# A graph layer on eight cores: the last unit's second half goes by quarters of 128 columns

## The chip, the cores and the metric

The kernel runs on the eight cores of one Trainium2 chip. Each core computes 1,024 of the 8,192 rows of the output, with no exchange between cores. The time is that of the slowest core, in microseconds (us) of the device: 164.72 us before the change, the median of three runs (164.64 to 164.78).

## The reference

`x` has 8,192 rows of 128 features and `adj` is 8192 x 8192, with positive entries at its edges and zeros elsewhere. What is computed:

```
pos = adj > 0;  neg = adj < 0
node = [pos @ x, neg @ x] @ node_weight + node_bias
edge = (adj @ x) @ edge_weight + edge_bias
out  = layernorm(x + relu(node) + edge)      # over the 128 features, no scale or shift
```

## The kernel before

**Tiles and units.** A core's 1,024 rows are two blocks of 512. `adj` is stored transposed, so that its rows lie along the columns of a product: one unit is 2,048 contracted nodes (four tiles of 128 on each of 128 partitions, `TILES` = 4) by the 512 rows of a block, 1 MB. Units are counted by `g`, 0 to `ALL` - 1 = 31, and `work_order` (line 49) says which block and unit `g` is; block 1, called `LAST`, comes last.

**One unit.** ScalarE rounds the unit to the type `fp32r` (`adj_hi`, line 348) and adds up its negatives (line 339); VectorE makes the mask of positive entries (line 410) and the remainder `adj_lo` (line 417). `x` is split in the same way into `x_hi` and `x_lo`. TensorE then makes two products per tile into `mask_ps` (`times_mask`, line 564) and three into `edge_ps` (`times_adj`, line 571): hi by hi, lo by hi, hi by lo. The tile of `x` is the stationary operand and is loaded for every product; the columns that stream are the block's rows.

**A block's end.** The sums of a block, 128 features by 512 rows, go out of PSUM and are the stationary operand of one more product per group of 128 rows (`project`, line 583) with the weights, in plain f32; each such product shows as two records. Then come bias, relu, `x`, the batch statistics, the square root on ScalarE (`sqrt_var`, line 353), the reciprocal (`invert_std`, line 461), the normalising (`rows_of`, line 466) and the store. For block 0 all this lies beside later units.

**The last three units.** For block 1 `times_adj` is split by rows: the first half of the columns (row groups 0 and 1, 256 columns) of all three units is finished first, into `edge_ps[LAST]` (`first_half`, line 630), and signals `half_done`. ScalarE evicts it into `edge_support` (line 351, called at 383), with what the other units left there for groups 2 and 3. TensorE goes on with the second half of the three units (`second_half`, line 634) in another bank, `rest_ps` = `edge_ps[0]`, and inserts `total_ps` (line 648), which gives a flag on negative entries, and `project_edge(2)`, the projection of groups 0 and 1, behind the first of the three. While the second half runs, VectorE finishes groups 0 and 1.

**The end.** After the last product VectorE adds `rest_ps` and `edge_support` for groups 2 and 3 into `rest_support` (line 525); TensorE meanwhile brings the sum of all other terms into PSUM with an identity product (`add_sum`, line 598) and then adds the projection onto it (`project_rest`, line 602), in the bank `rest_out_ps[s]` of each group. VectorE takes statistics of both groups (line 529), aggregates both (line 458), ScalarE takes one root for both, VectorE one reciprocal, and `rows_of` writes each group, which is then stored: group 2 from the queue of SyncE, group 3 from that of ScalarE (line 388). `rounds` (line 249) lists these stores.

**Order.** All order is written by hand: each engine runs its own list, and semaphores join them. If the flag finds negative entries, a further pass runs, which these inputs don't need.

Of the kernel before, what the change touches and what calls it, by code (L numbers as in the profile page):

```python
# [26 lines left out]
ALU = mybir.AluOpType  # L27
# [4 lines left out]
P = 128  # L32
# [32 lines left out]
def adj_resnorm(nc, adj, x, params, out):  # L65
# [40 lines left out]
    with ExitStack() as stack:  # L106
# [42 lines left out]
        w_pos_sb, w_neg_sb, w_edge_sb, b_node_sb, b_edge_sb = (params_sb[:, n] for n in range(5))  # L149

        total_ps = mask_ps[0][0:1, 0:1]
        rest_ps = edge_ps[0]

        rest_out_ps = {s: bank[:, 0:F] for s, bank in zip(range(HALF, SUBS), (mask_ps[LAST], mask_ps[0]))}
        neg_ps = mask_ps[0]
# [16 lines left out]
        split_used = semaphore("split_used")  # L172
        mask_evicted = semaphore("mask_evicted")
        half_done = semaphore("half_done")
        identity_cleared = semaphore("identity_cleared")
        identity_set = semaphore("identity_set")
        edge_evicted = semaphore("edge_evicted")
# [151 lines left out]
        @block.scalar  # L329
        def _(act):  # L330
            def round_x(n):
                wait_x(act, n)
                act.activation(x_hi[:, slice(*x_pieces[n])], x_raw(n), ACT.Copy).then_inc(x_hi_ready, 1)  # L333

            def add_up_negatives(g):
                if g >= 2:

                    act.wait_ge(negatives_added, g - 1)
                act.activation(relu_out[:, g % 2], raw[:, g % RAW_RING], ACT.Relu, scale=NEG_SCALE,  # L339
                               accum_out=neg_sums[:, g:g + 1]).then_inc(negatives_added, 1)  # L340

            def round_adj(g, i):
                span = cols(*pieces(g)[i])
                wait_unit(act, g, i)
                if g >= SPLIT_RING:

                    act.wait_ge(split_used, through(g - SPLIT_RING))
                act.activation(adj_hi[:, g % SPLIT_RING, span], raw[:, g % RAW_RING, span], ACT.Copy).then_inc(hi_ready, 1)  # L348

            def evict_edge(b):  # L350
                act.activation(edge_support[:], edge_ps[b][:], ACT.Copy).then_inc(edge_evicted, 1)  # L351

            def sqrt_var(s0, s1, nth):
                act.wait_ge(moments_ready, nth)
                act.activation(std[:, s0:s1], mean_var[:, s0:s1, 1], ACT.Sqrt, bias=eps_sb[:]).then_inc(std_ready, 1)  # L355


            act.dma_start(raw[:, 0, cols(*pieces(0)[0])], adj_source(0, 0)).then_inc(head_loaded[0], 16)
            act.wait_ge(constants_set, 2)
            act.activation(std[:, 0:1], eps_sb[:], ACT.Sqrt)  # L360
            for g in range(ALL):
                if g == FIRST_DONE + EVICT_AT:

                    act.wait_ge(split_used, through(FIRST_DONE - 1))
                    evict_edge(0)
                if g == FIRST_DONE + SQRT_AT:
                    sqrt_var(0, SUBS, 1)
                for i in range(len(pieces(g))):
                    if g == 0:
                        for n in x_due(g, i):  # L370
                            round_x(n)
                    round_adj(g, i)
                    if g > 0:
                        for n in x_due(g, i):
                            round_x(n)

                if g >= NEG_LAG:
                    add_up_negatives(g - NEG_LAG)
            for g in range(ALL - NEG_LAG, ALL):
                add_up_negatives(g)  # L380

            act.wait_ge(half_done, 1)
            evict_edge(LAST)
            sqrt_var(0, HALF, 2)
            sqrt_var(HALF, SUBS, 3)
            b, s0, s1 = rounds[-1]
            act.wait_ge(normed_ready, len(rounds))
            act.dma_start(out[b, :, s0 * F:s1 * F], normed[:, s0:s1].rearrange("p s f -> p (s f)")).then_inc(stored, 16)


            act.wait_ge(flag_ready, 1)
            with act.If(act.value_load(none_negative[0:1, 0:1]) == 0):
                for n, (_, s0, s1) in enumerate(again):
                    sqrt_var(s0, s1, 3 + n + 1)

        @block.vector
        def _(dve):
# [120 lines left out]
            dve.wait_ge(stored, 16)  # L518
            normalise(0, HALF)

            dve.wait_ge(half_done, 2)
            dve.wait_ge(edge_evicted, 2)
            for s in range(HALF, SUBS):
                span = slice(s * P, (s + 1) * P)
                dve.tensor_tensor(rest_support[:, span], rest_ps[:, span], edge_support[:, span], ALU.add).then_inc(
                    rest_evicted, 1)
            for s in range(HALF, SUBS):
                dve.wait_ge(edge_projected, 3 + s - HALF)
                dve.bn_stats(stats[:, s], rest_out_ps[s])  # L529
            aggregate(HALF, SUBS)  # L530
            invert_std(HALF, SUBS, 3)
            for s in range(HALF, SUBS):
                rows_of(s, rest_out_ps[s]).then_inc(normed_ready, 1)


# [1 line left out]
            with dve.If(dve.value_load(none_negative[0:1, 0:1]) == 0):  # L537
                for k in range(ALL):
                    g = ALL + k
                    b = k // UNITS  # L540
                    dve.wait_ge(raw_loaded[g % RAW_RING], arrivals(g))

                    dve.wait_ge(mask_used, through(g - MASK_RING))
                    dve.tensor_scalar(mask[:, g % MASK_RING], raw[:, g % RAW_RING], 0.0, None,
                                      ALU.is_lt).then_inc(mask_ready, 1)
                    if k % UNITS == UNITS - 1:

                        dve.wait_ge(mask_used, through(g))
                        dve.tensor_copy(mask_support[:], neg_ps[:]).then_inc(mask_evicted, 1)
                        add_node(b, BLOCKS + b + 1)  # L550
                        dve.wait_ge(node_added, BLOCKS + b + 1)
                        if b == LAST:
                            dve.wait_ge(edge_projected, len(rounds) + 1)
                        add_edge(b)
                        dve.wait_ge(edge_added, BLOCKS + b + 1)
                        mean_and_var(0, SUBS)
                        invert_std(0, SUBS, 3 + b + 1)

                        dve.wait_ge(stored, 16 * (len(rounds) + b))
                        normalise(0, SUBS)  # L560

        @block.tensor
        def _(pe):
# [78 lines left out]
            first_half(ALL - 2)  # L642
            project_node(LAST)
            first_half(ALL - 1, last=True).then_inc(half_done, 1)
            second_half(ALL - 3, first=True)
            pe.wait_ge(constants_set, 2)
            pe.wait_ge(summed_up, 1)
            pe.matmul(total_ps, neg_total[:], ones[:], start=True, stop=True).then_inc(total_ready, 1)
            project_edge(2)
            second_half(ALL - 2)  # L650
            second_half(ALL - 1, last=True).then_inc(half_done, 1)

            pe.wait_ge(identity_set, 1)
            pe.wait_ge(node_added, BLOCKS)

            pe.wait_ge(flag_ready, 1)
            for s in range(HALF, SUBS):
                add_sum(s)
            for s in range(HALF, SUBS):
                project_rest(s, s - HALF + 1)  # L660


            pe.wait_ge(flag_ready, 1)
# [60 lines left out]
```

## Time and profile before

| | |
|---|---|
| median of three runs | 164.72 us |
| the profiled execution | 164.52 us |
| its span, slowest core | 162.7 us (cores: 162.0 to 162.7) |
| TensorE busy | 157.0 us, 96% |
| VectorE busy | 133.7 us, 82% |
| ScalarE busy | 133.3 us, 82% |

All durations of rows are from the profiled execution, and its own time stands beside its span: 1.8 us lie around the span. "PE" is TensorE's matmuls, "PEld" its weight loads, "DVE" VectorE, "ACT" ScalarE, "SPq" and "ACTq" the queues that issue DMAs. A PE record of a product goes on until its result is modelled to be in PSUM, so records overlap: the pace of products is read from the distance of their starts. Where several instructions of a line are merged, "x4" gives their number.

### The profile page before, as it was taken

What the parts mean: (1) busy time and instruction counts of PE and PEld (TensorE: products, weight loads), DVE (VectorE), ACT (ScalarE), POOL (GpSimd) and SP (SyncE); (2) the same over time, 40 slices, a digit from 0 to 9 for tenths busy, and PEclk for the clock granted to TensorE, in tenths of its full rate; (3) what the DMA queues carried; (4) which work ended last, traced back from release to release, by engine and by line L of the source; (5) the groups of instructions that cost most, each with busy time, mean ns of one, the idle gap of its engine ahead of it and who ended that gap; (6) DMA issues with size and microseconds to landing.
All of it is one profiled execution on the core that took longest, in us unless ns stands there. A gap on an engine that the chain in (4) does not pass through costs nothing.

```text
span 162.7 us, 1964 instructions; the slowest of 8 cores (162.0 to 162.7 us)
## 1 busy us (share of the span) xinstructions
PE 157.0 (96%) x728; PEld 127.7 (78%) x728; DVE 133.7 (82%) x133; ACT 133.3 (82%) x122; POOL 0.8 (0%) x8
## 2 busy tenths in 40 slices
PE   7999999999999999999999999999999999999990
PEld 2568688878888888888888888888888888889990
DVE  0689989898899999999999987798777979984363
ACT  4475999999899999999999999889889099997100
POOL 1000000000000000000000000000000000000000
PEclk9999999999999999999999999999999999999999
DMA  5999999999889999999899777667666523500011
GB/s 122 203 314 315 358 337 308 306 306 320 260 230 329 305 311 305 332 318 338 294 364 290 264 264 246 248 246 258 252 258 222 197 109 109 213 0 0 0 36 38
DMA packets 8075, 38.75 MB, mean 238 GB/s; under 512 B 896, under 2 KB 1536, under 8 KB 4608
## 3 DMA queue, kind: packets, MB, share of 16 engines
q1 hardware_dynamic: 7776, 38.28, 72.2%
q10 hardware_dynamic: 288, 0.33, 0.7%
q8 instruction: 7, 0.11, 0.3%
q14 instruction: 4, 0.03, 0.1%
HBM read 38.08 MB, written 0.52 MB: 237 GB/s over the span
## 4 chain that ended last, share of the span: by engine, by line
PE 86%; DMA 6%; SPq 3%; DVE 2%; ACT 1%; issue 0%; DVEq 0%
PE edge_ps L578 17%; PE edge_ps L580 17%; PE edge_ps L579 17%; PE mask_ps L567 16%; PE mask_ps L568 16%; DMA raw<-adj 6%; SPq L278 2%; PE node_out_ps L586 1%; PE edge_out_ps L586 1%; SPq L257 1%; DVE adj_lo L417 1%; ACT adj_hi L348 1%; DVE normed L467 0%; DVE stats L529 0%; PE mask_ps L600 0%
## 5 line engine op out<-in xcount | busy, mean ns | idle before, releaser
L417 DVE TENSOR_TENSOR adj_lo<-raw,adj_hi 128x2048 fp32r<-128x2048 f32 (+2 forms) x41 | 74.7, 1821 | 7.3 <-ACT adj_hi L348 6.9
L348 ACT ACTIVATE adj_hi<-raw 128x2048 fp32r<-128x2048 f32 (+2 forms) x41 | 62.8, 1536 | 9.1 <-DMA raw<-adj 5.9
L339 ACT ACTIVATE relu_out<-raw 128x2048 bf16<-128x2048 f32 x32 | 60.6, 1894 | 0.0
L578 PE MATMUL edge_ps<-adj_hi,x_hi 128*128 128x512 f32 (+1 forms) x140 | 52.6, 376 | 0.5 <-DVE adj_lo L417 0.4
L580 PE MATMUL edge_ps<-adj_hi,x_lo 128*128 128x512 f32 (+1 forms) x140 | 52.0, 371 | 0.0
L579 PE MATMUL edge_ps<-adj_lo,x_hi 128*128 128x512 f32 (+1 forms) x140 | 52.0, 371 | 0.0
L567 PE MATMUL mask_ps<-mask,x_hi 128*128 128x512 f32 x128 | 50.2, 393 | 0.0
L568 PE MATMUL mask_ps<-mask,x_lo 128*128 128x512 f32 x128 | 49.9, 390 | 0.0
L410 DVE TENSOR_SCALAR mask<-raw 128x2048 fp32r<-128x2048 f32 (+2 forms) x41 | 40.5, 989 | 7.8 <-PE mask_ps L568 7.0
L578 PEld LDWEIGHTS edge_ps<-adj_hi,x_hi 128*128 128x128 f32 x140 | 26.4, 188 | 6.8 <-DVE adj_lo L417 2.4
L580 PEld LDWEIGHTS edge_ps<-adj_hi,x_lo 128*128 128x128 f32 x140 | 26.4, 188 | 4.6
L579 PEld LDWEIGHTS edge_ps<-adj_lo,x_hi 128*128 128x128 f32 x140 | 26.4, 188 | 4.5
L567 PEld LDWEIGHTS mask_ps<-mask,x_hi 128*128 128x128 f32 x128 | 24.0, 188 | 5.4 <-issue 0.4
L568 PEld LDWEIGHTS mask_ps<-mask,x_lo 128*128 128x128 f32 x128 | 24.0, 188 | 4.9
L355 ACT ACTIVATE std<-mean_var,eps_sb 128x2 f32<-128x2 f32 (+1 forms) x3 | 0.9, 296 | 10.5 <-DVE mean_var L458 10.5
L402 DVE TENSOR_TENSOR x_lo<-x_stage,x_hi 128x1024 fp32r<-128x1024 f32 x7 | 8.5, 1220 | 0.0
L333 ACT ACTIVATE x_hi<-x_stage 128x1024 fp32r<-128x1024 f32 x7 | 7.3, 1046 | 0.0
L611 PE MATMUL mask_ps<-warm 128*128 128x512 bf16 x14 | 5.5, 576 | 1.2 <-DVE warm L475 1.2
L339 ACT ACTIVATION_READ_ACCUMULATOR relu_out<-raw 128x1 f32 x32 | 6.0, 187 | 0.0
L611 PEld LDWEIGHTS mask_ps<-warm 128*128 128x128 bf16 x14 | 1.8, 138 | 4.3 <-issue 3.0
L402 DVE TENSOR_TENSOR x_lo<-x_own,x_hi 128x128 fp32r<-128x128 f32 (+2 forms) x3 | 1.5, 512 | 3.7 <-ACT x_hi L333 3.7
L351 ACT ACTIVATE edge_support<-edge_ps 128x512 f32<-128x512 f32 x2 | 1.2, 598 | 3.7 <-PE edge_ps L580 3.7
(37 smaller groups left out, 27.4 us busy)
## 6 DMA issues: line engine op xcount, KB each, us to landing
raw<-adj SPq DMA_DIRECT2D x27, 1024.0 KB, 6.9
x_stage<-x SPq DMA_DIRECT2D x7, 512.0 KB, 8.8
raw<-adj SPq DMA_DIRECT2D x6, 512.0 KB, 11.5
raw<-adj SPq DMA_DIRECT2D x7, 256.0 KB, 7.4
params_sb<-params SPq DMA_DIRECT2D x1, 320.0 KB, 8.6
raw<-adj ACTq DMA_DIRECT2D x1, 256.0 KB, 3.4
x_own<-x SPq DMA_DIRECT2D x1, 256.0 KB, 8.2
out<-normed SPq DMA_DIRECT2D x1, 256.0 KB, 2.1
```

Of the source, the lines that this page charges most:

```text
L333: act.activation(x_hi[:, slice(*x_pieces[n])], x_raw(n), ACT.Copy).then_inc(x_hi_ready, 1)
L339: act.activation(relu_out[:, g % 2], raw[:, g % RAW_RING], ACT.Relu, scale=NEG_SCALE, accum_out=neg_sums[:, g:g + 1]).then_inc(negatives_a ...
L348: act.activation(adj_hi[:, g % SPLIT_RING, span], raw[:, g % RAW_RING, span], ACT.Copy).then_inc(hi_ready, 1)
L402: dve.tensor_tensor(x_lo[:, span], x_raw(n), x_hi[:, span].bitcast(F32), ALU.subtract).then_inc(x_lo_ready, 1)
L410: dve.tensor_scalar(mask[:, g % MASK_RING, span], raw[:, g % RAW_RING, span], 0.0, None, ALU.is_gt).then_inc(mask_ready, 1)
L417: dve.tensor_tensor(adj_lo[:, g % SPLIT_RING, span], raw[:, g % RAW_RING, span], adj_hi[:, g % SPLIT_RING, span].bitcast(F32), ALU.subtrac ...
L567: pe.matmul(into[:], x_tile(x_hi, u, t), mask_unit[:, cols(t, t + 1)], start=first, stop=False)
L568: mm = pe.matmul(into[:], x_tile(x_lo, u, t), mask_unit[:, cols(t, t + 1)], start=False, stop=last)
L578: pe.matmul(into[:, rows], x_tile(x_hi, u, t), hi, start=first and t == t0, stop=False)
L579: pe.matmul(into[:, rows], x_tile(x_hi, u, t), lo, start=False, stop=False)
L580: mm = pe.matmul(into[:, rows], x_tile(x_lo, u, t), hi, start=False, stop=last and t == t1 - 1)
L611: pe.matmul(mask_ps[LAST][:], warm[:, 0:P], warm[:], start=True, stop=True)
```

## The change

A quarter is a group of 128 rows. Group 2 ("third") stays in `rest_ps`; group 3 ("fourth") of the last unit alone gets a bank of its own, `last_ps` = `edge_ps[LAST]`, which the eviction has freed. TensorE now runs: three of four tiles of the second half of unit `ALL - 3`; the flag and `project_edge(2)`; the fourth tile; unit `ALL - 2` as before, with 256 columns; the last unit's third quarter (12 products of 128 columns); two of four tiles of its fourth quarter (6 products); `add_sum` and `project_rest` of the third; the other two tiles of the fourth quarter (6 products); `add_sum` and `project_rest` of the fourth. VectorE sums the third, adds what `rest_ps` holds for the fourth onto `edge_support` (signal `sums_carried`), takes the third's statistics, sums the fourth, aggregates the third, takes the fourth's statistics, aggregates them, and then, for each group in turn, the reciprocal and `rows_of`. ScalarE takes two roots of one group each.

```diff
@@ names @@
-        rest_ps = edge_ps[0]
+        rest_ps, last_ps = edge_ps[0], edge_ps[LAST]
+        sums_carried = semaphore("sums_carried")
@@ scalar @@
-            sqrt_var(HALF, SUBS, 3)
+            for s in range(HALF, SUBS):
+                sqrt_var(s, s + 1, 3 + s - HALF)
@@ vector @@
+            third, fourth = slice(HALF * P, (HALF + 1) * P), slice((HALF + 1) * P, COLS)
             dve.wait_ge(half_done, 2)
             dve.wait_ge(edge_evicted, 2)
+            dve.tensor_tensor(rest_support[:, third], rest_ps[:, third], edge_support[:, third], ALU.add).then_inc(
+                rest_evicted, 1)
+            dve.tensor_tensor(edge_support[:, fourth], edge_support[:, fourth], rest_ps[:, fourth], ALU.add).then_inc(
+                sums_carried, 1)
+            dve.wait_ge(edge_projected, 3)
+            dve.bn_stats(stats[:, HALF], rest_out_ps[HALF])
+            dve.wait_ge(half_done, 3)
+            dve.wait_ge(sums_carried, 1)
+            dve.tensor_tensor(rest_support[:, fourth], last_ps[:, fourth], edge_support[:, fourth], ALU.add).then_inc(
+                rest_evicted, 1)
+            aggregate(HALF, HALF + 1)
+            dve.wait_ge(edge_projected, 4)
+            dve.bn_stats(stats[:, HALF + 1], rest_out_ps[HALF + 1])
+            aggregate(HALF + 1, SUBS)
             for s in range(HALF, SUBS):
-                span = slice(s * P, (s + 1) * P)
-                dve.tensor_tensor(rest_support[:, span], rest_ps[:, span], edge_support[:, span], ALU.add).then_inc(
-                    rest_evicted, 1)
-            for s in range(HALF, SUBS):
-                dve.wait_ge(edge_projected, 3 + s - HALF)
-                dve.bn_stats(stats[:, s], rest_out_ps[s])
-            aggregate(HALF, SUBS)
-            invert_std(HALF, SUBS, 3)
-            for s in range(HALF, SUBS):
+                invert_std(s, s + 1, 3 + s - HALF)
                 rows_of(s, rest_out_ps[s]).then_inc(normed_ready, 1)
@@ tensor @@
-            second_half(ALL - 3, first=True)
+            MOST, MID, NEXT = TILES - 1, TILES // 2, HALF + 1
+            times_adj(rest_ps, ALL - 3, 0, MOST, HALF, SUBS, first=True)
             pe.wait_ge(constants_set, 2)
             pe.wait_ge(summed_up, 1)
             pe.matmul(total_ps, neg_total[:], ones[:], start=True, stop=True).then_inc(total_ready, 1)
             project_edge(2)
-            second_half(ALL - 2)
-            second_half(ALL - 1, last=True).then_inc(half_done, 1)
+            times_adj(rest_ps, ALL - 3, MOST, TILES, HALF, SUBS)
+            times_adj(rest_ps, ALL - 2, 0, TILES, HALF, SUBS)
+            times_adj(rest_ps, ALL - 1, 0, TILES, HALF, NEXT, last=True).then_inc(half_done, 1)
+            times_adj(last_ps, ALL - 1, 0, MID, NEXT, SUBS, first=True)
             pe.wait_ge(identity_set, 1)
             pe.wait_ge(node_added, BLOCKS)
+            add_sum(HALF)
+            project_rest(HALF, 1)
+            times_adj(last_ps, ALL - 1, MID, TILES, NEXT, SUBS, last=True).then_inc(half_done, 1)
             pe.wait_ge(flag_ready, 1)
-            for s in range(HALF, SUBS):
-                add_sum(s)
-            for s in range(HALF, SUBS):
-                project_rest(s, s - HALF + 1)
+            add_sum(NEXT)
+            project_rest(NEXT, 2)
```

## Rows read from the trace of the kernel before

**Rows 1.** The page's first part: engine, busy us, share of the span, instructions.

```profile
PE 157.0 (96%) x728; PEld 127.7 (78%) x728; DVE 133.7 (82%) x133; ACT 133.3 (82%) x122; POOL 0.8 (0%) x8
```

**Rows 2.** The chain of waits, its end: start us, us, what.

```profile
157.62 0.44 PE mask_ps L600 x4
158.06 0.44 PE mask_ps L605 x2
158.53 0.52 DVE stats L529 x2
...
159.12 0.26 DVE mean_var L458 x2
...
160.49 0.17 DVE normed L467
```

**Rows 3.** The timeline of PE: start us, us, engine, line, operation, out<-in, form, count.

```profile
147.27 0.39 PE L567 MATMUL mask_ps<-mask,x_hi 128*128 128x512 f32 x1
147.50 0.39 PE L568 MATMUL mask_ps<-mask,x_lo 128*128 128x512 f32 x1
...
156.02 0.28 PE L578 MATMUL edge_ps<-adj_hi,x_hi 128*128 128x256 f32 x1
...
157.34 0.28 PE L580 MATMUL edge_ps<-adj_hi,x_lo 128*128 128x256 f32 x1
```

**Rows 4.** The timeline of DVE, last 6 us; in brackets idle before, and releaser.

```profile
156.68 0.60 DVE L467 TENSOR_SCALAR normed<-summed,mean_var,rstd 128x128 f32<-128x128 f32 x2
157.66 0.29 DVE L525 TENSOR_TENSOR rest_support<-edge_ps,edge_support 128x128 f32<-128x128 f32 x1 [0.37 <-PE edge_ps L580]
158.53 0.30 DVE L529 BATCH_NORM_STATS2 stats<-mask_ps 128x6 f32<-128x128 f32 x1 [0.38 <-PE mask_ps L605]
159.12 0.18 DVE L458 BATCH_NORM_AGGREGATE mean_var<-stats 128x2 f32<-128x6 f32 x1
159.73 0.17 DVE L463 RECIPROCAL rstd<-std 128x2 f32<-128x2 f32 x1 [0.36 <-ACT std L355]
159.93 0.41 DVE L467 TENSOR_SCALAR normed<-mask_ps,mean_var,rstd 128x128 f32<-128x128 f32 x1
160.26 0.40 DVE L467 TENSOR_SCALAR normed<-mask_ps,mean_var,rstd 128x128 f32<-128x128 f32 x1
```

**Rows 5.** The timeline of ACT and its DMA queue, last 11 us.

```profile
152.58 0.60 ACT L351 ACTIVATE edge_support<-edge_ps 128x512 f32<-128x512 f32 x1 [3.00 <-PE edge_ps L580]
159.40 0.29 ACT L355 ACTIVATE std<-mean_var,eps_sb 128x2 f32<-128x2 f32 x1 [2.96 <-DVE mean_var L458]
160.69 0.36 ACTq L388 DMA_DIRECT2D out<-normed  x1
```

**Rows 6.** Busy time by stretch: stretch, us, engines, PEclk, DMA share, GB/s.

```profile
156.00:158.00 2.00, 2.00 (x18) 1.87 (x17) 1.23 (x7) 0.30 (x1) 0.00 (x0) 1.00 0.00 0
```

**Rows 7.** The timeline of PE: the last projections, first and last record of four.

```profile
158.00 0.38 PE L605 MATMUL mask_ps<-params_sb,rest_support 128*128 128x128 f32 x1
...
158.44 0.28 PE L605 MATMUL mask_ps<-params_sb,rest_support 128*128 128x128 f32 x1
```

**Rows 8.** The timeline of PEld: weight loads whose product had to wait for them.

```profile
150.84 0.19 PEld L578 LDWEIGHTS edge_ps<-adj_hi,x_hi 128*128 128x128 f32 x1
150.95 0.19 PEld L579 LDWEIGHTS edge_ps<-adj_lo,x_hi 128*128 128x128 f32 x1
...
158.00 0.19 PEld L605 LDWEIGHTS mask_ps<-params_sb,rest_support 128*128 128x128 f32 x1
158.11 0.30 PEld L605 LDWEIGHTS mask_ps<-params_sb,rest_support 128*128 128x128 f32 x2
```

**Rows 9.** The timeline of PE around `project_edge(2)`: products before and behind it.

```profile
153.34 0.28 PE L580 MATMUL edge_ps<-adj_hi,x_lo 128*128 128x256 f32 x1
...
154.50 0.36 PE L578 MATMUL edge_ps<-adj_hi,x_hi 128*128 128x256 f32 x1
154.70 0.28 PE L579 MATMUL edge_ps<-adj_lo,x_hi 128*128 128x256 f32 x1
```

More of the change, by code:

```diff
@@ L393, in _ @@
                 for n, (_, s0, s1) in enumerate(again):
-                    sqrt_var(s0, s1, 3 + n + 1)
+                    sqrt_var(s0, s1, len(rounds) + n + 1)
         @block.vector
@@ L556, in _ @@
                         mean_and_var(0, SUBS)
-                        invert_std(0, SUBS, 3 + b + 1)
+                        invert_std(0, SUBS, len(rounds) + b + 1)
                         dve.wait_ge(stored, 16 * (len(rounds) + b))
```

## The prediction, made before the change was run

> **What bounds the kernel now.** I read the busy shares of the engines first: TensorE is busy 96% of the span [rows 1]. That share says only that the long loop belongs to TensorE; the change lies behind the loop, so I went to the chain of waits at its end. There the reader is to see one strand: products of `edge_ps` on TensorE until the identity products follow them, the last projections, then the batch statistics on VectorE, and two rows of `normed` as the last compute work [rows 2]. Two queries of the timeline say how long each part is. TensorE's last stage, the second half of the last unit, is 12 products of 256 columns from 156.02 to 157.34, and the last record ends at 157.34 + 0.28 = 157.62 [rows 3]. From there the tail to the end of the last `normed` (160.26 + 0.40 = 160.66) is 3.04 us [rows 4], and the last store is issued at 160.69 [rows 5], 2.0 us before the span ends at 162.7. TensorE's granted clock is 1.00 in this stretch [rows 6], its upper level of 2.4 GHz; TensorE does not pause in it after the change either, so I let the clock alone.
>
> **What one TensorE product costs at each width.** Everything hangs on this. Products of 512 columns start 0.23 us apart; those of 256 start (157.34 - 156.02) / 11 = 0.120 us apart [rows 3]. The trace has no rounded-f32 product (`fp32r`) of 128 columns, which is what the change brings 24 of. Every product loads its own 128x128 weights, a record of 0.19 us. What a load really occupies shows where it isn't hidden: the projection that waits for VectorE has its load at 158.00, the next load starts 0.11 us later, and its first matmul record takes 0.38 instead of the 0.28 of the last one of its line, 0.10 more [rows 7, 8]. After the projections of the node part, with the load of the first `edge_ps` product exposed, the next load again starts 0.11 behind (150.84, 150.95) [rows 8]. So one load occupies about 0.11 us, and today it fits just under a product of 256 columns. For 128 columns three prices stand:
> - 0.067 us if only the columns count: the line through 0.23 at 512 and 0.12 at 256 falls by 0.053 for 128 columns fewer. That is the lower end.
> - 0.11 us if the load sets the pace.
> - 0.22 us if such a narrow product costs what a plain f32 product of 128 columns does: two records 0.11 apart (four records of two projections start from 158.00 to 158.44, the first 0.10 late) [rows 7]. That is the upper end.
> I take 0.11, the row of the same load of the same size, and keep both ends.
>
> The Trainium skill, "TensorE: Matmul & The Clock Gate", section "Back-to-back issue gap", gives a warm gap of columns / 2.4 plus 2.5 ns, some 56 ns at 128 columns, and by it 24 products would take an estimated 1.34 us. Its section "LDWEIGHTS (loading the stationary operand)" gives columns / 1.2, some 107 ns for 128, and by that they would take 2.57 us. The exposed loads here, 0.10 to 0.11 us, agree with the second; for the first no product below 256 columns speaks.
>
> **The change part by part, by the clock of the trace.**
>
> 1. *Order ahead of the last unit.* Three of the twelve 256-column products of unit `ALL-3` go behind `total_ps` and `project_edge(2)`. The products are the same, so the last unit starts at 156.02 as before. The projection of the first half starts 3 x 0.12 = 0.36 earlier. Its wait is for ScalarE's eviction, 152.58 + 0.60 = 153.18 [rows 5], while the ninth product starts at 153.34 [rows 9]: still no stall. The first half's chain on VectorE then ends at 156.92 instead of 156.68 + 0.60 = 157.28 [rows 4]. This gains nothing by itself, only room for step 3.
>
> 2. *Twelve products of 256 columns become 24 of 128.* 24 x 0.11 = 2.64 against 12 x 0.12 = 1.44: +1.20. At the ends 24 x 0.067 = 1.61 (+0.17) and 24 x 0.22 = 5.28 (+3.84).
>
> 3. *The third group is summed and projected in between.* Its twelve products start from 156.02 to 156.02 + 11 x 0.11 = 157.23 and end, with a record of some 0.22 (0.28 less half of a 0.11 stream), at 157.45. VectorE (free at 156.92) starts the sum at 157.49, ends it 0.29 later at 157.78 [rows 4], and TensorE may project from 157.83. TensorE meanwhile has six products of the fourth group (to 158.00) and `add_sum`, two records of 0.11 (to 158.22), so the added wait costs nothing, with 0.39 to spare. All last products queue behind that waiting instruction; at 0.067 the same sum puts TensorE there 0.05 us or so late at most. The four records of `add_sum` and projection, 4 x 0.11 = 0.44, used to run after the last product, the first two under VectorE's sum; now they stand before the last six: +0.44. The return to `fp32r` costs 154.70 - 154.50 = 0.20 instead of 0.12 today [rows 9]; with loads setting the pace it is part of 0.11 per load, at 0.067 it is +0.1.
>
> 4. *The last product.* Six more loads bring its start to 158.99 and its end to 159.21: 157.62 + 1.20 + 0.44 - 0.06 for the shorter record, within rounding.
>
> 5. *VectorE's queue in between.* The second sum (`rest_ps` onto `edge_support`, `fourth`) goes right behind the first and is done by 158.0. Then VectorE waits for the third projection (158.22 to 158.61), with the fourth's sum queued behind it; `bn_stats` of the third takes 158.65 to 158.95, before the last product ends at 159.21. `aggregate` of the third and its `sqrt` on ScalarE, idle there for 2.96 us [rows 5], lie beside the fourth's projection. Cost 0.
>
> 6. *The tail after the last product.* Now 3.04. After: 0.04 to VectorE, sum 0.29, 0.05 to the load, 0.53 from the load to `bn_stats` (158.00 to 158.53), one `bn_stats` 0.30 instead of two in 0.52, 0.07 to one `bn_aggr` of 0.18 instead of two in 0.25: 1.46. Then ScalarE's `sqrt` is back after 0.03 + 0.29 + 0.04, at 1.82 [rows 2, 4, 5]. But the loop puts the third's reciprocal (0.17) and its `normed` (0.20 behind that, 0.33 pitch) ahead, so the fourth's reciprocal starts at 1.46 + 0.20 + 0.33 = 1.99, its `normed` 0.20 later and ends at 2.60. The tail loses 0.44. The two stores at the end stay as they are; the third's, on SP's queue, is issued 0.5 instead of 0.3 us ahead of the last, and the SP queue holds nothing else by then. I count 0 for it and give it 0.1 either way.
>
> Sum: +1.20 + 0.44 - 0.06 - 0.44 = +1.14 us. The profiled execution took 164.52 us (span 162.7 and 1.8 around it), the median of the runs 164.72, 0.20 above. So 164.52 becomes 165.66, and the median 165.86: 165.9.
>
> **The rivals.**
> - *Columns alone.* At 0.067 a product, steps 2 and 3 give +0.17 + 0.44 + 0.1, the record is 0.06 shorter and the tail 0.44 less: +0.21, that is 164.9. For it: 512 and 256 columns lie on one line. Against it: both are at or above the 0.11 of a load, so the line doesn't say what happens below.
> - *The plain f32 price.* At 0.22, +3.84 + 0.44 - 0.44 = +3.8, that is 168.6. For it: the only 128-column f32 products in the trace cost this. Against it: they are two records each, of another operand type, and 512 columns of `fp32r` take no more than one record of 0.23.
> - *Not slower, by the tail.* If a quarter costs half of a half or less, the middle projection (0.44) is repaid by the tail (0.44) and what is left goes by the pace: the sum crosses zero at about 0.058 us a product, and at 0.05 it would be 24 x 0.017 = 0.4 less than the first rival: 164.5. It needs loads that hide below 0.06, though today's show 0.10 to 0.11 when exposed.
> - *The wait takes over.* The middle projection waits for the third's sum and holds the last products. Its price is zero above 0.07 a product and under 0.1 below; it only adds to the first rival.
>
> **How the numbers follow.** Load-bound pace, 165.9 (own range 165.4 to 166.4: pace 0.095 to 0.125, and 0.1 for the stores): 0.60. Plain f32 price or on the way to it: 0.18. Columns alone: 0.13. Not slower by the tail: 0.09. All four contain the wait. The range is from 164.9, the bound at 0.067, to 168.7, the bound at 0.22; the unknown price makes it this wide. What a measurement of this kernel can tell from no change is about 0.2%, 0.33 us. Slower: 0.60 + 0.18 + 0.03 of the third = 0.81. Same: 0.10 + 0.06 = 0.16. Faster: 0.03.
>
> **What would show it.** In the changed profile the 24 products and their weight loads start 0.11 apart (load-bound), 0.07 (columns) or 0.22 (f32 price); the last unit starts near 156.0; the middle projection has no idle time of TensorE ahead of it; the last product ends near 159.2; from there to the last `normed` 2.6 us. The prediction falls if the starts are at either other pace, or if TensorE stands at the middle projection although the third's sum is done, or if the tail is not shorter by about 0.4.

## The result

The changed kernel takes 166.25 us (median of 6 runs, 166.08 to 166.69) against 164.75 us for the kernel before beside it (6 runs): ratio 1.0087, 95% interval 1.0068 to 1.0106, that is +1.43 us (1.12 to 1.75). It is slower, as forecast, 0.35 us above the predicted 165.9 and inside the likeliest case's own range.

The profiled execution of the changed kernel took 166.69 us, the longest of its runs, with a span of 164.7 us. Its page begins like that of before [rows 1]:

```profile
PE 158.4 (96%) x740; PEld 129.0 (78%) x740; DVE 133.6 (81%) x135; ACT 133.5 (81%) x123; POOL 0.8 (0%) x8
```

Nothing in these shares tells what happened. The timeline of TensorE in the last stage does (lines 587 to 589 are the products of `times_adj`, 609 is `add_sum`, 614 `project_rest`); it answers [rows 3, 7]:

```profile
156.46 0.28 PE L589 MATMUL edge_ps<-adj_hi,x_lo 128*128 128x256 f32 x1
156.58 0.22 PE L587 MATMUL edge_ps<-adj_hi,x_hi 128*128 128x128 f32 x1
156.64 0.28 PE L588 MATMUL edge_ps<-adj_lo,x_hi 128*128 128x128 f32 x1
156.76 0.27 PE L589 MATMUL edge_ps<-adj_hi,x_lo 128*128 128x128 f32 x1
156.87 0.27 PE L587 MATMUL edge_ps<-adj_hi,x_hi 128*128 128x128 f32 x1
...
158.43 0.27 PE L589 MATMUL edge_ps<-adj_hi,x_lo 128*128 128x128 f32 x1
158.54 0.44 PE L609 MATMUL mask_ps<-summed,identity 128*128 128x128 f32 x2
158.82 0.39 PE L614 MATMUL mask_ps<-params_sb,rest_support 128*128 128x128 f32 x2
158.96 0.31 PE L587 MATMUL edge_ps<-adj_hi,x_hi 128*128 128x128 f32 x1
159.10 0.28 PE L588 MATMUL edge_ps<-adj_lo,x_hi 128*128 128x128 f32 x1
...
159.55 0.28 PE L589 MATMUL edge_ps<-adj_hi,x_lo 128*128 128x128 f32 x1
```

The reader is to see the starts. From the second narrow product (156.64) to the eighteenth (158.43) they lie 1.79 / 16 = 0.112 us apart, hardly less than the 0.120 of products twice as wide. Only the first narrow one is followed after 0.06: its load lay under a wide product. From the second on the loads set the distance: in the timeline of the loads they start at 156.59, 156.70 and 156.81, and the records that had to wait for one are 0.06 longer (0.28 against 0.22). Projection and identity product stand between 158.54 and 158.96 with no wait ahead of them.

The chain of waits of the changed kernel from there (start, us, what; "issue" is waiting for nothing that the profile shows), to be laid beside [rows 2]:

```profile
159.71 0.13 PE edge_ps L589
159.84 0.02 issue
159.86 0.30 DVE rest_support L534
160.16 0.04 issue
160.21 0.50 PE mask_ps L614 x2
160.71 0.02 issue
160.73 0.30 DVE stats L538
...
161.10 0.18 DVE mean_var L460
161.29 0.06 DVE rstd L465
...
161.37 0.41 DVE normed L469
161.78 0.08 DVE rstd L465
...
161.89 0.41 DVE normed L469
```

Of the fourth group only the sum, projection, statistics and aggregate are left on it, and behind them stand the reciprocal and `normed` of both groups; the last `normed` ends 2.47 us after the last product, against 3.04 before.

Two anchors make kernels comparable to 0.01 us, since the start of the last stage moves by more than that from core to core: the start of VectorE's first operation on the node sums (`add_node` of the last block), and the end of the last `normed`. All eight cores of an execution agree on the distance within 0.01 to 0.04, `half_columns` apart. The table gives it with three more lengths, read from the timelines of all cores: the stretch from the first product of the last unit's second half (in `two_tiles` and `one_tile`, its first narrow one) to the last `normed`, the mean over the cores from the issue of the last store to the end of the span (with spans to 0.001 us; the 2.24 and 2.10 in two of the expectations below come from spans to 0.1), and how far a run's time lies above its longest span (a mean where there are several runs).

| kernel | node sums to last normed | stretch | last store to end of span | above the span |
|---|---|---|---|---|
| before | 9.51 | 4.65 | 2.08 | 1.80 |
| change | 10.58 | 5.72 | 2.22 | 2.03 |
| `half_columns` | 10.55 (five cores) | 5.68 | 2.21 | 1.99 |
| `half_load_b` | 9.58 | 4.72 | 2.32 | 2.00 |
| `no_middle` | 10.34 | 5.48 | 2.19 | 2.04 |
| `flag_back` | 10.58 | 5.71 | 2.30 | 2.07 |
| `two_tiles` | 10.00 | 4.41 | 2.30 | 2.01 |
| `one_tile` | 9.46 | 3.52 | 2.41 | 2.03 |
| `joint_tail` | 11.27 | 6.40 | 2.02 | 1.91 |
| `wide_split` | 9.72 | 4.85 | 1.98 | 1.80 |
| `one_semaphore` | 9.51 | 4.65 | 2.08 | 1.78 |
| `long_code` | 9.51 | 4.65 | 2.07 | 1.82 |
| change, no branch | 10.58 | 5.71 | 1.99 | 2.00 |
| before, no branch | 9.51 | 4.65 | 1.99 | 1.80 |

So the 1.43 us are +1.07 between the anchors, +0.13 behind the last store's issue and +0.23 around the span. That this adds up to 1.43 is in part luck: the second term is a mean over the cores of one execution, while the time goes by the slowest core, and ahead of the first anchor the two profiled executions differ by 0.17 on the mean of the cores, with single cores anywhere from 150.3 to 151.7 us.

### The profile page after: what moved, and what is told of

Same layout as the page of the kernel before. It is cut to its first block, busy times and chain, and to the rows that moved or that the text cites. A ratio compares the mean times of both kernels' runs of the same rounds, so it can differ in the third digit from the quotient of the medians.

```text
span 164.7 us, 1993 instructions; the slowest of 8 cores (163.1 to 164.7 us)
## 1 busy us (share of the span) xinstructions
PE 158.4 (96%) x740; PEld 129.0 (78%) x740; DVE 133.6 (81%) x135; ACT 133.5 (81%) x123; POOL 0.8 (0%) x8
## 4 chain that ended last, share of the span: by engine, by line
PE 81%; DMA 8%; SPq 4%; issue 2%; DVE 2%; ACT 1%; DVEq 0%; ACTq 0%
PE edge_ps L587 16%; PE edge_ps L588 16%; PE edge_ps L589 16%; PE mask_ps L577 15%; PE mask_ps L576 15%; DMA x_stage<-x 8%; SPq L279 3%; PE node_out_ps L595 1%; SPq L258 1%; PE edge_out_ps L595 1%; DVE adj_lo L419 1%; ACT adj_hi L349 1%; DVE normed L469 0%; PE mask_ps L614 0%; ACT relu_out L340 0%
## 5 line engine op out<-in xcount | busy, mean ns | idle before, releaser
L587 PE MATMUL edge_ps<-adj_hi,x_hi 128*128 128x512 f32 (+2 forms) x144 | 53.6, 372 | 0.6 <-DVE adj_lo L419 0.4
L588 PE MATMUL edge_ps<-adj_lo,x_hi 128*128 128x512 f32 (+2 forms) x144 | 53.0, 368 | 0.0
L589 PE MATMUL edge_ps<-adj_hi,x_lo 128*128 128x512 f32 (+2 forms) x144 | 53.0, 368 | 0.0
L587 PEld LDWEIGHTS edge_ps<-adj_hi,x_hi 128*128 128x128 f32 x144 | 27.1, 188 | 6.7 <-DVE adj_lo L419 2.2
L589 PEld LDWEIGHTS edge_ps<-adj_hi,x_lo 128*128 128x128 f32 x144 | 27.1, 188 | 4.6
L588 PEld LDWEIGHTS edge_ps<-adj_lo,x_hi 128*128 128x128 f32 x144 | 27.1, 189 | 4.5
L356 ACT ACTIVATE std<-mean_var,eps_sb 128x1 f32<-128x1 f32 (+2 forms) x4 | 1.2, 296 | 11.5 <-DVE mean_var L460 11.5
```

The lines of the kernel that those rows point to most:

```text
L587: pe.matmul(into[:, rows], x_tile(x_hi, u, t), hi, start=first and t == t0, stop=False)
L588: pe.matmul(into[:, rows], x_tile(x_hi, u, t), lo, start=False, stop=False)
L589: mm = pe.matmul(into[:, rows], x_tile(x_lo, u, t), hi, start=False, stop=last and t == t1 - 1)
```

## The experiments

**What sets the pace of the narrow products.** Two kernels change one size each in the 24 products of the last unit.

`half_load_b`, half the weights in 21 of the 24 products. Three load all 128: the last one into `rest_ps` and the first and last into `last_ps` (the expectation counts two of these). `half_load`, with half the weights in all 24, gave no time.

```diff
   the first of three products; the other two likewise:
-  pe.matmul(into[:, rows], x_tile(x_hi, u, t), hi, ...)
+  pe.matmul(into[0:P // 2, rows], x_tile(x_hi, u, t)[:, 0:P // 2], hi, ...)
```

> 22 of the 24 products of 128 columns load only the first 64 columns of their x tile (the first and the last product of a bank load all 128), so half of the features lack most of the last unit in row groups 2 and 3. Theory, the weight load sets the pace: a load of 64 columns occupies about 0.055 us, then the columns count, and the products start 0.065 to 0.075 apart; the stretch from the first product of the last unit's second half to the end of the last normed falls from 5.72 to about 4.8. Rival, a narrow product costs 0.11 whatever it loads: pace 0.11, stretch 5.72.

The timeline of TensorE in `half_load_b`:

```profile
156.90 0.22 PE L602 MATMUL edge_ps<-adj_hi,x_hi 128*64 128x128 f32 x1
156.96 0.22 PE L603 MATMUL edge_ps<-adj_lo,x_hi 128*64 128x128 f32 x1
...
157.49 0.22 PE L603 MATMUL edge_ps<-adj_lo,x_hi 128*64 128x128 f32 x1
157.55 0.27 PE L605 MATMUL edge_ps<-adj_hi,x_lo 128*128 128x128 f32 x1
157.66 0.27 PE L600 MATMUL edge_ps<-adj_hi,x_hi 128*128 128x128 f32 x1
157.77 0.22 PE L603 MATMUL edge_ps<-adj_lo,x_hi 128*64 128x128 f32 x1
```

With 64 columns of weights the same 128 streamed columns start (157.49 - 156.90) / 10 = 0.059 us apart, and at the two products that load all 128 the distance goes back to 0.11 (157.55 to 157.66 to 157.77). The stretch fell to 4.72, a little below the expected 4.8.

`half_columns`, half the streamed columns:

```diff
-  rows = slice(s0 * P, s1 * P)
+  rows = slice(s0 * P, s0 * P + P // 2)
```

> The 24 products stream 64 columns of their quarter and load the full 128x128 weights, so half the rows of groups 2 and 3 get no share of the last unit. Theory, the load sets the pace: the products still start 0.11 us apart and the stretch stays at 5.7 (records shorter by 0.03). Rival, a price per column (below 256 columns a column costs twice what it costs above): pace 0.06, stretch about 4.6.

```profile
156.88 0.20 PE L598 MATMUL edge_ps<-adj_hi,x_hi 128*128 128x64 f32 x1
156.91 0.28 PE L599 MATMUL edge_ps<-adj_lo,x_hi 128*128 128x64 f32 x1
157.02 0.28 PE L600 MATMUL edge_ps<-adj_hi,x_lo 128*128 128x64 f32 x1
157.13 0.28 PE L598 MATMUL edge_ps<-adj_hi,x_hi 128*128 128x64 f32 x1
```

In this timeline of `half_columns` 64 columns cost the same 0.11 as 128, and the stretch is 5.68. The two runs leave one reading: each product costs the longer of its load and its stream. The load of 128 columns occupies 0.112 us, and below 256 streamed columns it is the longer one. The first pair of the narrow products (0.06 at 128 columns, 0.03 at 64) shows what the stream alone would cost. At 64 columns of weights load and stream cost nearly the same, so the 0.059 bounds both and doesn't tell them apart. The Trainium skill, "TensorE: Matmul & The Clock Gate", section "LDWEIGHTS (loading the stationary operand)", has loads at columns / 1.2, 107 ns for 128 and 53 for 64; the 0.112 agrees with it within 5%, and the 0.059 is no less than the 53. Its gap of columns / 2.4 plus 2.5 ns (section "Back-to-back issue gap"), 56 ns at 128, is given there for single products, without their loads. It agrees with the 0.06 of the pair whose load was hidden and with no other narrow product of full weights; the prediction had set it beside a stream in which each product has its load.

**What a tile by quarters costs.** `two_tiles` keeps the first two tiles of the last unit wide:

```diff
-  times_adj(rest_ps, ALL - 1, 0, TILES, HALF, NEXT, last=True).then_inc(half_done, 1)
-  times_adj(last_ps, ALL - 1, 0, MID, NEXT, SUBS, first=True)
+  times_adj(rest_ps, ALL - 1, 0, MID, HALF, SUBS)
+  times_adj(rest_ps, ALL - 1, MID, TILES, HALF, NEXT, last=True).then_inc(half_done, 1)
+  times_adj(last_ps, ALL - 1, MID, MOST, NEXT, SUBS, first=True)
   ...
-  times_adj(last_ps, ALL - 1, MID, TILES, NEXT, SUBS, last=True).then_inc(half_done, 1)
+  times_adj(last_ps, ALL - 1, MOST, TILES, NEXT, SUBS, last=True).then_inc(half_done, 1)
```

> Only the last two of the last unit's four tiles go by quarters (12 narrow products), the first two with 256 columns; the middle projection stays, behind the first three of the fourth's six products. Theory, each tile by quarters costs 6 x 0.112 - 3 x 0.12 = 0.31: node sums of VectorE to the end of the last normed (9.51 us before, 10.58 after the change) falls by 0.62 to 9.96, with no wait at the middle projection. Rival, with six products less the middle projection comes before the third's sum is in: TensorE waits there and it stays above 10.1.

Measured 10.00 between the anchors: 0.58 less than the change for two tiles, 0.29 a tile, where 0.31 was worked out. At that price all four tiles make up 1.16 of the change.

**The middle projection.** `no_middle` puts it behind the last product, and lets VectorE sum the fourth ahead of the third's statistics:

```diff
-  add_sum(HALF); project_rest(HALF, 1)
   times_adj(last_ps, ALL - 1, MID, TILES, NEXT, SUBS, last=True).then_inc(half_done, 1)
+  add_sum(HALF); project_rest(HALF, 1)
```

> All 24 narrow products run in one go; the third group's identity product and projection stand behind them, and VectorE sums the fourth before it takes the third's statistics. Theory, the middle projection costs its 0.44 us on the path and the tail gives back little for it when it stands behind: the last product ends 0.44 earlier, TensorE then reaches the fourth's projection about 0.1 late, the stretch falls from 5.72 to about 5.35 and the time by 0.3 to 0.4 us. Rival, the middle projection is free because the tail needs it early: stretch 5.7 to 6.0, time the same or worse.

The last product ended 0.45 us earlier behind the node sums (7.66 against 8.11), as expected, but between the anchors only 0.24 remained of the 0.37 forecast (10.34). Time: 1.0069 (1.0037 to 1.0102) of the kernel before, too near the change's 1.0087 to tell the two apart. The timeline of VectorE shows where the missing 0.13 is:

```profile
160.23 0.29 DVE L532 TENSOR_TENSOR rest_support<-edge_ps,edge_support 128x128 f32<-128x128 f32 x1 [0.86 <-PE edge_ps L589]
160.73 0.30 DVE L535 BATCH_NORM_STATS2 stats<-mask_ps 128x6 f32<-128x128 f32 x1 [0.20 <-PE mask_ps L614]
161.10 0.18 DVE L460 BATCH_NORM_AGGREGATE mean_var<-stats 128x2 f32<-128x6 f32 x1
161.20 0.27 DVE L538 BATCH_NORM_STATS2 stats<-mask_ps 128x6 f32<-128x128 f32 x1
161.66 0.18 DVE L460 BATCH_NORM_AGGREGATE mean_var<-stats 128x2 f32<-128x6 f32 x1 [0.20 <-issue]
```

The last aggregate stands 0.20 us idle for nothing that the profile shows. Elsewhere 0.07 go by between statistics and aggregate (160.73 + 0.30 = 161.03 to 161.10 in the change), so 0.12 to 0.16, by core, is too much. Less that, all eight cores are at 10.20, 0.38 below the change, as forecast. The projection thus costs its 0.45 on TensorE, and the tail gives only some 0.07 of it back.

**The order ahead of the last unit.** `flag_back` undoes it:

```diff
-  times_adj(rest_ps, ALL - 3, 0, MOST, HALF, SUBS, first=True)
+  times_adj(rest_ps, ALL - 3, 0, TILES, HALF, SUBS, first=True)
   ...
-  times_adj(rest_ps, ALL - 3, MOST, TILES, HALF, SUBS)
```

> The flag and the projection of groups 0 and 1 go back behind all twelve products of the second half of the third last unit; the rest is the change. Theory, that move is worth nothing: VectorE is free 0.59 us before the third's sum is due and needs 0.36 of it; stretch 5.72. Rival, the first half's chain then runs into the third's sum: it starts late and the stretch grows by 0.1 to 0.3.

10.58, unchanged. VectorE's idle time ahead of the third's sum fell by 0.36, from 0.59 to 0.23, in this timeline of `flag_back`, and was still not used up:

```profile
157.41 0.60 DVE L469 TENSOR_SCALAR normed<-summed,mean_var,rstd 128x128 f32<-128x128 f32 x2
158.24 0.29 DVE L526 TENSOR_TENSOR rest_support<-edge_ps,edge_support 128x128 f32<-128x128 f32 x1 [0.23 <-PE edge_ps L589]
```

**The split end.** `joint_tail` is the change with the end as before; `wide_split` is the kernel before with the split end.

```diff
   joint_tail, VectorE (ScalarE takes one root for both):
-  aggregate(HALF, HALF + 1); ...; aggregate(HALF + 1, SUBS)
-  for s in range(HALF, SUBS): invert_std(s, s + 1, 3 + s - HALF); rows_of(s, ...)
+  aggregate(HALF, SUBS); invert_std(HALF, SUBS, 3)
+  for s in range(HALF, SUBS): rows_of(s, ...)
   wide_split, VectorE (ScalarE takes a root for each):
   for s in range(HALF, SUBS):
       dve.bn_stats(stats[:, s], rest_out_ps[s])
+      aggregate(s, s + 1)
-  aggregate(HALF, SUBS); invert_std(HALF, SUBS, 3)
   for s in range(HALF, SUBS):
+      invert_std(s, s + 1, 3 + s - HALF)
       rows_of(s, ...)
```

> The change with the end as before: both groups aggregated together, one root, one reciprocal, then both normed. Theory, by the rows of the changed kernel: one more bn_aggr 0.07, and the third's normed no longer lies beside the last root, 0.3; the stretch grows from 5.72 to about 6.05, node sums to last normed from 10.58 to 10.9. Rival, the split end is worth nothing because the third's reciprocal and normed delay the fourth's: 5.7. Also looked at: what lies above the longest span (1.80 before, 2.03 in all kernels of the change so far); 1.8 here would put it on the split end, 2.03 on something else.

> The kernel before, TensorE's list untouched, with the split end alone: statistics, aggregate, root, reciprocal and normed for each group by itself. Theory: with both sums complete at the same moment the split end gains nothing, the third's aggregate stands ahead of the fourth's statistics; node sums to last normed 9.45 to 9.6 (9.51 before). Rival, it is the split end and not the early third that shortened the tail: 9.1 to 9.3. Above the longest span: 1.8 if TensorE's list is what added 0.23, 2.03 if the split end did.

`joint_tail` grew to 11.27 where 10.9 was expected, and `wide_split` to 9.72 where 9.45 to 9.6 was. Both have the idle time without a releaser again, in the timelines of VectorE first of `joint_tail`, then of `wide_split`:

```profile
160.52 0.18 DVE L459 BATCH_NORM_AGGREGATE mean_var<-stats 128x2 f32<-128x6 f32 x1
160.92 0.18 DVE L459 BATCH_NORM_AGGREGATE mean_var<-stats 128x2 f32<-128x6 f32 x1 [0.22 <-issue]
```

```profile
160.25 0.16 DVE L464 RECIPROCAL rstd<-std 128x1 f32<-128x1 f32 x1 [0.22 <-issue]
```

The idle time understates the delay, as such records otherwise overlap. Two aggregates start 0.07 apart in the kernel before (two in 0.25), here 0.40: `joint_tail` is 0.33 late, and less that it is at 10.94, as forecast. So in the change the split end is worth 0.69 - 0.33 = 0.36, about the 0.33 worked out; the likely reason, that the third group is through its statistics early, rests on `wide_split`. Less its 0.22, or the some 0.3 by which this reciprocal is late once the overlap is counted, `wide_split` is at 9.50 or 9.42: without the early third group the split end is worth 0.1 at most. Time of `wide_split`: 1.001 (0.9981 to 1.004).

**Fewest narrow products.** `one_tile` goes by quarters in the last tile alone, with the fourth's three products right behind the third's and no projection between.

```diff
-  times_adj(rest_ps, ALL - 1, 0, TILES, HALF, NEXT, last=True).then_inc(half_done, 1)
-  times_adj(last_ps, ALL - 1, 0, MID, NEXT, SUBS, first=True)
+  times_adj(rest_ps, ALL - 1, 0, MOST, HALF, SUBS)
+  times_adj(rest_ps, ALL - 1, MOST, TILES, HALF, NEXT, last=True).then_inc(half_done, 1)
+  times_adj(last_ps, ALL - 1, MOST, TILES, NEXT, SUBS, first=True, last=True).then_inc(half_done, 1)
   add_sum(HALF); project_rest(HALF, 1)
-  times_adj(last_ps, ALL - 1, MID, TILES, NEXT, SUBS, last=True).then_inc(half_done, 1)
```

> Only the last tile goes by quarters (three products for the third, three for the fourth), no projection between them, and VectorE sums the fourth before it takes the third's statistics. Theory: narrow products cost 0.31, the tail then gives back its 0.5 or so because the third's sum, projection and statistics lie beside the fourth's: node sums to the last normed about 9.25 to 9.35, 0.2 below the 9.51 of the kernel before; the time 0 to 0.2 us below it, 1.2 below the change. Rival, the fourth's projection queues behind the third's identity product and projection on TensorE and eats the gain: 9.5 or more.

9.46 between the anchors, 0.05 below the kernel before, not 0.2; time 1.0024 (1.0004 to 1.0044) of it, so it does not beat the kernel before: behind the last store and around the span it has the same extra time as the change, 0.33 and 0.23. The miss between the anchors is in two queues, VectorE's and TensorE's, in the timelines of `one_tile`:

```profile
158.77 0.29 DVE L526 TENSOR_TENSOR rest_support<-edge_ps,edge_support 128x128 f32<-128x128 f32 x1 [0.66 <-PE edge_ps L589]
158.98 0.28 DVE L528 TENSOR_TENSOR edge_support<-edge_support,edge_ps 128x128 f32<-128x128 f32 x1
159.36 0.29 DVE L532 TENSOR_TENSOR rest_support<-edge_ps,edge_support 128x128 f32<-128x128 f32 x1
```

```profile
159.45 0.39 PE L609 MATMUL mask_ps<-summed,identity 128*128 128x128 f32 x2
159.71 0.49 PE L614 MATMUL mask_ps<-params_sb,rest_support 128*128 128x128 f32 x2
```

The last product ended at 158.79 + 0.28 = 159.07, and the fourth's sum could have started at 159.10; it waited until 159.36 for the sum of `rest_ps` onto `edge_support` ahead of it. In the change that operation lies 1.3 us ahead and costs nothing. But TensorE was busy too, with the third's projection and the fourth's identity product, and could have followed with the fourth's projection at 159.67 (two records of 0.11 from 159.45); its record starts at 159.71 and, 0.10 longer than a record without a wait, waits for its load until about 159.81. So by estimate some 0.14 of the 0.26 is VectorE's, and the rest is the rival of the expectation, the projection queued on TensorE.

**Behind the last store, and around the span.** The last 0.36 us of the 1.43 needed runs of their own. The trace (the views leave branches out) shows what TensorE does after its last product: a branch past the code for negative entries. It starts 0.03 to 0.09 us after the last projection and takes 3.34 to 3.64 us in the change, 3.60 to 3.85 before. In both kernels TensorE is through it within 0.08 us of SyncE, which waits for the last store, on every core.

```diff
   after_no_branch, before_no_branch: TensorE's list ends here
-  with pe.If(pe.value_load(none_negative[0:1, 0:1]) == 0):
-      ...
```

> The change without TensorE's part of the pass for negative entries, which these inputs don't run: no branch at the end of TensorE's list. In the change that branch takes 3.3 to 3.6 us from 0.06 behind the last projection, and TensorE's end and SyncE's, which waits for the last store, fall within 0.06 us of each other on all cores. Theory, the branch (or its code being fetched beside the store) holds the end: from the issue of the last store to the end of the span 2.24 on the mean of the cores falls to about 2.0, stretch 5.72 unchanged; time 0.2 lower, and another 0.2 if the 2.03 above the span are its work too. Rival, the end is the store alone: 2.2, time unchanged.

> The kernel before without TensorE's part of the pass for negative entries. Theory: the last projection stands 0.35 us further ahead of the last store than in the change, so TensorE's branch just about keeps pace with the store: from the issue of the last store to the end of the span 2.10 falls to about 2.0, time 0 to 0.1 lower. Rival, the branch holds both kernels alike: 0.2 or more lower here too.

Without the branch both kernels end 1.99 us after the issue of the last store, on all cores within 1.95 to 2.05. So the branch holds the change's end by 0.22 on the mean of the cores (about 0.4 on three of them) and that of the kernel before by 0.10: the branch makes the difference of 0.13.

It isn't that TensorE comes late. SyncE's own last step, behind its wait for the stores, comes 1.92 us after the last store's issue in the change and 1.78 in the kernel before and in both kernels without the branch; TensorE is 0.02 and 0.04 behind SyncE. What grows is the time of the stores. The DMA records show a packet of 16 KB on an instruction queue that starts 1.0 to 1.3 us after the branch and that both kernels without it lack. It ends 0.23 to 0.40 us after the last store's issue in the kernel before, and 0.28 to 0.65 in the change. On each core of the change the last packet of the third group's store ends 0.41 to 0.48 us after it, and the three cores where it ends latest (0.59, 0.62, 0.65) have the longest ends (2.35, 2.39, 2.42, against 2.08 to 2.16). In `wide_split` and `joint_tail`, whose last projection stands 2.19 and 2.32 us ahead of the last store (1.98 in the kernel before, 1.63 in the change), the branch is there and the end is at 1.98 and 2.02. That the packet is what holds the stores up is read from these times; no run changes it alone.

The times of whole runs don't resolve it: 1.0079 (1.0051 to 1.0108) for the change without the branch, 0.9996 (0.996 to 1.0032) for the kernel before without it.

The time above the span stayed at 2.00 without the branch, so it is not its work. Two more kernels looked for it:

```diff
   one_semaphore:
+  sums_carried = semaphore("sums_carried")      # used by nothing
   long_code, at the end of the branch that isn't taken:
+  for _ in range(14):
+      pe.matmul(mask_ps[LAST][:], warm[:, 0:P], warm[:], start=True, stop=True)
```

> The kernel before with one more semaphore that nothing uses, the only thing in the change that all of its cores carry outside the last stage apart from its code. The runs of the kernel before lie 1.80 us above their longest span (13 runs, 1.75 to 2.04), those of the change 2.03 (6 runs). Theory, the semaphore is it: 2.0 to 2.1 here, stretch 4.64 unchanged. Rival, it is the code of the last stage or its end: 1.8 here.

> The kernel before with 14 more products of TensorE in the branch that is not taken, so TensorE's program is longer by about as much as in the change, and nothing that runs differs. Theory, the 0.23 us above the longest span come with the length of TensorE's program: 2.03 here, stretch 4.64. Rival: 1.80.

1.78 and 1.82: neither one more semaphore nor a longer program in the untaken branch does it, and `wide_split` (1.80) takes the split end alone off the list. The kernels with a narrow TensorE list all lie at 1.9 to 2.07; the lowest, 1.91 in the one run of `joint_tail`, is the one without the split end, and fits neither the 1.8 nor the 2.03 of its expectation. What in that list adds 0.23 us outside the recorded span stays open.

## Why the prediction was right, and where it missed

- *The price of a narrow product.* 0.11, the exposed load's row, was chosen over 0.067 and 0.22; measured 0.112. The two size experiments show the reason, too: load against stream. The prediction's lower end, 0.067, was not quite low enough for a stream alone: the pair whose load was hidden starts 0.06 apart.
- *Step 1, the order.* The last unit starts 4.86 us after the node sums in both kernels. Worth nothing, and its cover was not needed (`flag_back`).
- *Steps 2 and 4, 24 for 12.* The last product starts 2.97 us after the first (156.58 to 159.55), as worked out. That it fits to 0.01 is luck: the first pair is 0.05 closer than 0.11, and the pace of 0.112 and the 0.14 behind the middle projection make up for it. The record's end failed: 0.22 was taken for a narrow record, and a load-bound one takes 0.28, so the -0.06 wasn't there.
- *Step 3, the middle projection.* +0.45 on TensorE (`no_middle`), against 0.44, and no wait, 0.40 to spare: the third's sum ends at 158.07 + 0.29 = 158.36, and TensorE projects at 158.82.
- *Step 5, VectorE's queue.* Nothing late: the third's statistics end at 159.54 and the fourth's sum starts at 159.86, released by the last product.

The timeline of VectorE in the changed kernel has these steps; it answers [rows 4]:

```profile
158.07 0.29 DVE L526 TENSOR_TENSOR rest_support<-edge_ps,edge_support 128x128 f32<-128x128 f32 x1 [0.59 <-PE edge_ps L589]
...
159.24 0.30 DVE L531 BATCH_NORM_STATS2 stats<-mask_ps 128x6 f32<-128x128 f32 x1 [0.68 <-PE mask_ps L614]
159.86 0.29 DVE L534 TENSOR_TENSOR rest_support<-edge_ps,edge_support 128x128 f32<-128x128 f32 x1 [0.32 <-PE edge_ps L589]
...
161.10 0.18 DVE L460 BATCH_NORM_AGGREGATE mean_var<-stats 128x2 f32<-128x6 f32 x1
161.20 0.13 DVE L465 RECIPROCAL rstd<-std 128x1 f32<-128x1 f32 x1
```

- *Step 6, the tail.* 2.47 instead of 2.60, so a gain of 0.57 and not 0.44. The third's reciprocal starts before the fourth's aggregate has ended (161.20 against 161.28), where the prediction put it behind.
- *The sum between the anchors*: forecast +1.14, measured +1.07.
- *"The two stores at the end stay as they are", counted 0 and given 0.1 either way*, failed: +0.13. The prediction looked at when the stores are issued and not at TensorE's own list behind its last product. The change brings the last projection, and with it the branch, 0.35 us nearer to the last store's issue, and the stores take longer beside it.
- *The time around the span, taken as 1.8 in both*, failed by 0.23, for a reason that the runs don't settle. These two terms, less the 0.07 of the line above, make up nearly all of the 0.35 by which 165.9 was low.

## What to carry to other kernels

Before cutting a product narrower, find one product in the trace whose weight load is exposed, and read what the load occupies: when the streamed columns cost less than that, halving them saves nothing, and twice as many products cost twice as much. Work that is moved ahead to shorten a tail must be set against what its engine has to do in between (here the middle projection cost 0.45 and gave some 0.07 back), and one must look at what every engine does after its last useful instruction, not only at the chain that ends last.

## What was not expected of the hardware

- The clock can fall right behind a stream of products. In `half_columns`, on three of eight cores, TensorE's granted clock went to 0.50 (1.2 GHz) some 0.03 us ahead of the last projection. Until then TensorE had started a product of 64 columns every 0.11 us, then the identity products, and stood idle for only 0.07 us. On core 1 the last projection took 0.79 instead of 0.49, and these cores were 0.3 us later. Busy time by stretch of its core 1 (columns as in [rows 6]):

```profile
159.00:160.00 1.00, 1.00 (x11) 1.00 (x11) 0.30 (x1) 0.00 (x0) 0.00 (x0) 1.00 0.03 9
160.00:160.40 0.40, 0.33 (x3) 0.14 (x2) 0.29 (x1) 0.00 (x0) 0.00 (x0) 0.98 0.00 0
160.40:161.20 0.80, 0.79 (x2) 0.50 (x2) 0.18 (x1) 0.29 (x1) 0.00 (x0) 0.50 0.00 0
```

  In the change, on all cores, the clock stayed at 1.00 until TensorE had done its last projection. What makes the difference was not tried.
- The idle time of 0.19 to 0.23 without a releaser on VectorE stands at the same place of its list in the three kernels that show it, the 188th or 189th of its records, whichever instruction that is. Where VectorE waits there anyway, it can't be seen. What it is was not tried.
- A branch past code that isn't run costs TensorE 3.3 to 3.85 us in the two kernels, and a packet of 16 KB goes with it, beside the last stores.
